# Edge bins packed without padding in a four-layer graph network

### What is the reference?

```python
x = _layernorm(x + _L0_gnn_ref(x, node_vec1, src, dst, edge_attr_4, edge_attr_8, ...))  # messages: tensor product per edge
x = _layernorm(x + _L1_gnn_ref(x, edge_index, W0, b0, ...))  # four graph convolutions
x = _layernorm(x + _L2_gnn_ref(x, src, dst, ...))            # mean over edges, summed by src
x = _layernorm(x + _L3_gnn_ref(x, ..., edge_index))          # attention, softmax over the edges of a dst
# the sparse core of each:
msg = h[src] * norm[:, None]
out = jax.ops.segment_sum(msg, dst, num_segments=n_nodes)
```

### What was edited?

An edge's column is now a full one of its bin or one of the rests: every bin's last, incomplete chunk is packed with the rests of the other bins, and the rests come first. The six passes before attention go over 784 chunks (98 groups). The rests take up to 49 chunks at the head; in those columns the edges are hidden from the one-hot, their gathered rows (or products) are stored to a stash in DRAM, and each bin gets one more item: 128 rows loaded from its rest's start in the stash, multiplied by a one-hot masked to the rest's length, and added. The attention pass keeps 832 slots; their indices and places are loaded during the mean pass by 832 small DMAs of 128 x 2 words. The payload in DRAM is laid out by chunk, not by partition. Bins are ranked by their edge counts with products on TensorE; the 50 indirect DMAs for pads go; the positions are found 8 to 32 columns at a time in the block of the scatter, which waits for them cut by cut. Stores of the layers' tables go out during the pass.

```diff
-NG = 104
+NG = -(-TC // G8)
 NCH = NG * G8
-assert NCH >= (TC * P + NB * (P - 1)) // P
+AG = 104
+ACH = AG * G8
+LEFT = (NT * (P - 1) + TC * P - E) // P
+STASH = -(-(LEFT * P + P) // (G8 // 2 * P)) * 1
+MAXCUT = 32
+CUT = (0, 8, 24, 48) + tuple(range(48 + MAXCUT, TC, MAXCUT)) + (TC,)
...
 def sort_dve(c, s, dve, k, banks):
...
-    by_size(c, s, st, dve)
+    st(dve.tensor_scalar(s.below, s.size_key[0:NB, :], s.key_col, None, ALU.is_gt))
...
-    if k == "dst":
-        pads(c, s, st, dve)
...
-    in_order(c, s, st, dve, k)
-
-    terms = s.terms
-    st(dve.tensor_copy(total, split(pos[:, :])))
-    begins(dve, s, st, k, 0)
-    for b in range(NB):
-        if b + 1 < NB:
-            begins(dve, s, st, k, b + 1)
-        st.wait(but=1 if b + 1 < NB else 0)
-        st(dve.tensor_tensor(total, total, split(terms[b % 3]), ALU.add))
...
+def positions(c, s, dve, k, cut):
+    t, n = CUT[cut], CUT[cut + 1] - CUT[cut]
...
+    st(dve.tensor_tensor(hot, s.binf[:, t:t + n].unsqueeze(2).broadcast_to([P, n, NB]), each(c.iota_b[:, :]),
+                         ALU.is_equal)).wait()
+    st(dve.tensor_tensor(two_, hot, each(s.both[:, :]), ALU.mult))
+    st(dve.tensor_tensor(one_, hot, each(s.base[:, :]), ALU.mult)).wait(but=1)
+    st(dve.tensor_reduce(both, two_, AX.X, ALU.add)).wait(but=1)
+    st(dve.tensor_reduce(low, one_, AX.X, ALU.add)).wait(but=1)
...
 def sort_dst(c, A, s, table):
...
-            for b in range(NB):
-                pool.indirect_dma_start(s.dst_rows, bass.IndirectOffsetOnAxis(ap=s.pad_i[:, b:b + 1], axis=0),
-                                        c.pay[:, 0, 0, :], None).then_inc(s.pads_stored.sem, 16)
...
 def scatter_dst(c, A, s):
...
         def _(dve):
+            for cut in range(NCUTS):
+                positions(c, s, dve, "dst", cut)
+                if cut == EARLY - 1:
+                    ranked(c, s, dve, "dst", 0, (4, 5, 6, 7))
             sort_dve(c, s, dve, "src", (4, 5, 6, 7))
+            ranked(c, s, dve, "src", 1, (4, 5, 6, 7))
+            for cut in range(NCUTS):
+                positions(c, s, dve, "src", cut)
...
+                if q * G8 in CUT:
+                    c.hold(pool, s.located, s.located.n + CUT.index(q * G8) + 1)
...
+ENDS = tuple(LEFT + (k + 1) * (TC - LEFT) // NT for k in range(NT))
+LEFT_AT = tuple(e - 3 for e in ENDS)
...
+def left_hot(c, s, dve, k, of, loaded=0):
...
+    c.nc.vector.tensor_scalar(s.left_hot[:, k % 2, :], c.iota[:, :], c.left_lo[of][:, k, -1:], c.valid[of][:, k:k + 1],
+                              ALU.is_equal, ALU.mult).then_inc(c.left_hot.sem, 1)
+
+def left_product(c, s, pe, k, rows, ahead, loaded=16):
...
+    pe.matmul(c.ps[:, i % ahead, 0:rows.shape[2]], s.left_hot[:, k % 2, :], rows[:, k % 2, :],
+              start=True, stop=True).then_inc(c.mm.sem, 1)
+
+def left_load(c, s, sp, k, rows, begin):
...
+    if k >= 2:
+        sp.wait_ge(c.mm.sem, c.mm.n + left_item(k - 2) + 1)
+    sp.dma_start(rows[:, k % 2, :], s.stash[begin, 0:rows.shape[2]]).then_inc(c.left_loaded[k % 2].sem, 16)
...
 def aggregate(...):
...
         def _(sp):
+            layer.sp(sp)
+            for h in range(STASH):
+                landed = c.gathered[h % (2 * RING)]
+                sp.wait_ge(landed.sem, landed.n + 16 * half_group * (h // (2 * RING) + 1))
+                stash(c, s, sp, h, rows_of_half(c, s, h, used))
...
+            for b in range(NT + late):
+                if b < NT:
+                    left_load(c, s, sp, b, left_rows, begins_of_left(b))
...
+                if b >= late:
+                    layer.store(sp, b - late)
+                if slots:
+                    for g in range(b * SLOTS_EACH, min((b + 1) * SLOTS_EACH, AG)):
+                        load_slots(c, s, sp, g)
```

More of the change, by code:

```diff
@@ L274, in sort_dve @@
     st(dve.tensor_tensor(pos[:, :], s.run[:, :], s.mask[:, :], ALU.add)).wait()
+    sums = c.ps[:, banks[0], :]
+    cols, full, ones_ = s.cols[k], s.nch, c.ones[0:NB, :]
+    count, exc_f, exc_r, rank, f, r, start, end = s.col_i, *(cols[0:NB, i:i + 1] for i in range(7))
     dve.wait_ge(s.summed.sem, s.summed.n + 1)
-    st(dve.tensor_scalar(s.ci[:, :], c.ps[:, banks[0], 0:NB], float(P - 1), None, ALU.add)).wait()
-    st(dve.tensor_scalar(s.cj[:, :], s.ci[:, :], 7, None, ALU.arith_shift_right)).wait()
@@ new lines, in sort_dve @@
+    dve.sem_inc(s.ended.sem, 1)
+    st(dve.tensor_copy(full[:, :], s.cj[:, :])).wait()
+    st(dve.scalar_tensor_tensor(s.base[:, :], full[:, :], -float(P), sums[:, NB:2 * NB], ALU.mult, ALU.add))
+    ranks = c.ps[:, banks[1], :]
+    dve.wait_ge(s.turned.sem, s.turned.n + 1)
+    st(dve.tensor_scalar(c.left[k][:, :], ranks[:, 2 * NB:2 * NB + 1], 1.0 / P, None, ALU.mult)).wait()
+    st(dve.scalar_tensor_tensor(s.inc[:, :], ranks[:, 0:NB], c.left[k][:, 0:1], full[:, :], ALU.add, ALU.add)).wait()
@@ new lines, in ranked @@
+def ranked(c, s, dve, k, turn, banks):
+    cols = s.cols[k]
+    exc_f, exc_r, rank, f, r, start, end = (cols[0:NB, i:i + 1] for i in range(7))
+    st = Steps(dve, c.dve)
+    st(dve.tensor_copy(cols[0:NB, 0:3], c.ps[0:NB, banks[1], 2 * NB + 1:2 * NB + 4])).wait()
+    st(dve.tensor_tensor(start, exc_f, c.left[k][0:NB, :], ALU.add))
+    st(dve.tensor_scalar(s.of_rank, c.iota_b[0:NB, :], rank, None, ALU.is_equal)).wait()
+    st(dve.tensor_tensor(end, start, f, ALU.add))
+    st(dve.tensor_scalar(s.past[0:NB, :], c.iota_c[0:NB, :], start, None, ALU.is_ge)).wait()
+    st(dve.scalar_tensor_tensor(s.past[0:NT, :], c.iota_c[0:NT, :], end[0:NT, :], s.past[0:NT, :], ALU.is_lt,
@@ L308, in sort_dve @@
[L308 to L327, removed]
@@ L379, in end_sort, with end_ranked @@
 def end_sort(s):
-    for x in (s.counted, s.summed, s.ended, s.turned, s.passed, s.binned):
+    for x in (s.counted, s.summed, s.ended, s.turned):
         x.n += 1
+def end_ranked(s):
+    for x in (s.passed, s.binned):
+        x.n += 2
 def fields(c, s, dve, index, place, of_index, of_place):
@@ L495, in sort_dst, with in_slot, after @@
         m.shelf[h].n += 16 * ((ncut + 1 - h) // 2)
-def groups(eng, total, body, ahead=0, per=2):
-    turns = total // per
-    for h in range(per):
-        body(0, h)
-    with eng.Fori(1, turns - (ahead > 0)) as i:
-        for h in range(per):
-            body(i, h)
-    if ahead:
-        for h in range(per):
-            body(turns - 1, h)
-def written_out(total, body, per):
-    for i in range(total // per):
-        for h in range(per):
-            body(i, h)
-def after(i, h, by=1, per=2):
-    if h + by < per:
-        return i, h + by
-    return None if isinstance(i, int) and i == NG // per - 1 else (i + 1, h + by - per)
+def written_out(total, body, per):
+    for q in range(total):
+        body(q // per, q % per)
+def in_slot(r, per, total=NG):
+    return len(range(r, total, per))
+def after(i, h, by=1, per=2, total=NG):
+    q = i * per + h + by
+    return (q // per, q % per) if q < total else None
 def first(i):
@@ L705, in join_src, with item, left_item, done @@
     st(v.tensor_scalar(s.sum_i, s.sum_i, 255, None, ALU.bitwise_and)).wait()
-    st(v.tensor_scalar(c.lo["src"][:, :], s.sum_i, -1.0, None, ALU.add))
+    v.tensor_scalar(c.lo["src"][:, :], s.sum_i, -1.0, None, ALU.add).then_inc(s.joined.sem, 1)
+ENDS = tuple(LEFT + (k + 1) * (TC - LEFT) // NT for k in range(NT))
+LEFT_AT = tuple(e - 3 for e in ENDS)
+def item(t):
+    return t + sum(at < t for at in LEFT_AT)
+def left_item(k):
+    return LEFT_AT[k] + 1 + k
+def done(t):
+    return item(t - 1) + 1
+def all_added(k):
+    return done(ENDS[k])
 def load_bins(c, eng, k, q):
@@ L732, in one_hot, with add_item @@
                               places.broadcast_to([P, G8, P]), ALU.is_equal).then_inc(c.hot_ready.sem, 1)
-def add_chunk(c, dve, q, j, bin_, width, product):
-    dve.wait_ge(c.mm.sem, q * G8 + (c.mm.n + j + 1))
-    if not (first(q) and j == 0):
-        dve.wait_ge(c.added.sem, q * G8 + (c.added.n + j))
+def add_item(c, dve, i, bin_, width, product):
+    dve.wait_ge(c.mm.sem, c.mm.n + i + 1)
+    if i:
+        dve.wait_ge(c.added.sem, c.added.n + i)
     to = c.acc[:, bass.ds(bin_, 1), 0:width]
@@ new lines, with __init__, __call__ @@
+class Begin:
+    def __init__(self, c, k, eng):
+        self.c, self.k, self.eng, self.vals = c, k, eng, {}
+    def __call__(self, k, n=7):
+        if k % n == 0:
+            _, self.vals[k // n] = self.c.nc.values_load_multi_w_load_instructions(
+                self.c.begin[self.k][0:1, k:k + n], engines=[self.eng], min_val=0, max_val=NT * (P - 1),
+                skip_runtime_bounds_check_because="the sort makes them from the counts of the bins")
+        return bass.ds(self.vals[k // n][k % n], P)
@@ new lines, in left_load, with stash @@
+def left_load(c, s, sp, k, rows, begin):
+    if k % 4 == 0:
+        h = c.stashed[k // 4 % (2 * RING)]
+        sp.wait_ge(h.sem, h.n + 16 * (k // 4 // (2 * RING) + 1))
+    if k >= 2:
+        sp.wait_ge(c.mm.sem, c.mm.n + left_item(k - 2) + 1)
```

(138 more changed lines are left out.)

629 lines of the change are left out of this document (304 added, 325 removed).

### Where does the old version spend its time?

How to read it: one execution, slowest core, us unless ns; L and a number is a source line. 1 busy time by engine, 2 the same in 40 slices (tenths; PEclk the granted TensorE clock), 3 DMA queues, 4 the chain that set the end, 5 groups by cost and what they waited for, 6 DMA issues and landing times. The chain is left out here.

```text
span 8929.3 us, 101828 instructions
## 1 busy us (share of the span) xinstructions
PE 5763.8 (65%) x23330; PEld 4016.7 (45%) x23330; DVE 5438.9 (61%) x14749; ACT 3427.1 (38%) x10814; POOL 6384.1 (71%) x6764
## 2 busy tenths in 40 slices
PE   1776747666666666676666676666555555688885
PEld 1443424334344444444444444444444444566664
DVE  8605018888766666666656666444444444688887
ACT  1333327777544443333333333000001111466665
POOL 2677767777677777777767777777777777666664
PEclk6555557777788888989988888777865555677887
DMA  6111123443222223333333333333332222222221
GB/s 82 47 59 55 59 69 110 111 112 111 73 60 59 59 59 86 112 111 111 111 103 111 111 112 104 108 108 109 109 86 56 56 57 56 51 49 49 49 49 39
DMA packets 343667, 720.45 MB, mean 81 GB/s; under 512 B 125173, under 2 KB 180233, under 8 KB 342682
## 3 DMA queue, kind: packets, MB, share of 16 engines
q0 software_dynamic: 252928, 604.47, 25.0%
q1 hardware_dynamic: 89562, 105.99, 4.9%
q10 hardware_dynamic: 576, 3.48, 0.1%
HBM read 616.04 MB, written 97.44 MB: 80 GB/s over the span
## 5 line engine op out<-in xcount | busy, mean ns | idle before, releaser
L742 DVE TENSOR_TENSOR acc<-acc,ps 128x256 f32 (+3 forms) x4992 | 1872.4, 375 | 2035.8 <-PE ps L1635 1648.5
L1635 PE MATMUL ps<-rows,hot 128*128 128x256 f32 (+2 forms) x5824 | 1587.9, 416 | 1414.0 <-DMA rows<-table_gcn,index_dst 542.3
L949 POOL DMA_INDIRECT rows<-table_gcn,index_dst x2080 | 1981.0, 952 | 701.4 <-issue 608.4
L1635 PEld LDWEIGHTS ps<-rows,hot 128*128 128x128 f32 x5824 | 1193.5, 252 | 1826.7 <-issue 815.8
L1529 ACT ACTIVATE ut<-u,fld 128x128 f16<-128x128 f16 x1664 | 575.5, 393 | 1647.5 <-DVE u L1572 1644.2
L949 POOL DMA_INDIRECT rows<-table_gat,index_dst x832 | 785.1, 944 | 376.9 <-issue 240.2
L949 POOL DMA_INDIRECT rows<-table_mean,index_src x832 | 785.4, 944 | 266.4 <-issue 249.3
L949 POOL DMA_INDIRECT rows<-table_lin,index_dst x832 | 785.1, 944 | 261.9 <-issue 248.1
L922 PE MATMUL ps<-prod,hot 128*128 128x257 f32 x1664 | 665.2, 539 | 391.8 <-DVE prod L883 330.0
L1620 PE MATMUL ps<-prod,ut 128*128 128x416 f16 x3328 | 835.4, 380 | 0.0
L949 POOL DMA_INDIRECT hot_v<-table_gcn,index_dst x624 | 592.3, 949 | 190.1 <-issue 180.6
(11 more groups left out here) (348 smaller groups left out, 10366.1 us busy)
## 6 DMA issues: line engine op xcount, KB each, us to landing
fld<-dst_rows SPq DMA_DIRECT2D x104, 544.0 KB, 3.8
rows<-table_gcn,index_dst POOLq DMA_INDIRECT x2080
table_gcn<-acc SPq DMA_DIRECT2D x147, 128.0 KB
rows<-table_lin,index_dst POOLq DMA_INDIRECT x832
rows<-table_mean,index_src POOLq DMA_INDIRECT x832
rows<-table_gat,index_dst POOLq DMA_INDIRECT x832
pay<-table_gcn,index_dst POOLq DMA_INDIRECT x624
hot_v<-table_gcn,index_dst POOLq DMA_INDIRECT x624
```

What stands on the lines that cost most here:

```text
L742: c.nc.vector.tensor_tensor(to, to, product, ALU.add).then_inc(c.added.sem, 1)
L949: pool.indirect_dma_start(to(q, j), None, table, bass.IndirectOffsetOnAxis(ap=c.idx[k][:, t:t + 1], axis=0)).then_inc(c.gathered[q % per]. ...
L1635: pe.matmul(c.ps[:, bank(q, j), 0:used], c.hot[:, r % 2, j, :], row_of(c, s, r, j, used), start=True, stop=True).then_inc(c.mm.sem, 1)
```

### How fast was the old version?

| what | us |
|---|---|
| time of the profiled kernel, median of the runs | 8,934.56 |
| span of the profiled execution | 8,929.3 |
| GpSimd busy | 6,384.1 (71%) |
| TensorE busy | 5,763.8 (65%) |
| VectorE busy | 5,438.9 (61%) |
| ScalarE busy | 3,427.1 (38%) |
| first and last scatter of the payload | 272.1 and 1,280.0 |
| VectorE: positions of dst summed up | 244.1 |
| message pass, first and last gather | 1,302.6 and 2,340.0 |
| four convolution passes, first and last gather | 2,374.2 and 6,601.0 |
| mean pass, first and last gather | 6,615.0 and 7,652.7 |
| attention pass, first and last gather | 7,669.7 and 8,814.7 |

### Did it help?

Change in run time: -3.6%.

The kernel after the change takes 8,619.24 us (median of four runs, 8,604.41 to 8,621.4), against 8,933.4 us before (median of four runs, one more than above), measured on the same chip: a ratio of 0.9643, interval 0.9631 to 0.9656. It is faster by 314 us. The forecast was 8,505 us with a range of 8,440 to 8,600, so the direction was right and the size was not: 114 us of the gain did not arrive.

A forecast was written before the change was run, and what follows sets the result against it. GpSimd was taken to bound the kernel around the change. From 8,934.6 us, 350 for fewer gathers and 100 for the earlier scatter came off and 20 for drag and stash went on: 8,505 us, 8 times in 10 between 8,440 and 8,600.

The forecast's parts named there:

- the plain product 48 x 1.25 us: Six passes before attention: 48 fewer gathers of 1.25 us each, 60 us a pass, 360 us before a deduction for messages.
- the attention pass that was to stay as it is: Attention pass: keeps 832 chunks, so no gain was forecast there.
- The start: Before the scatter: ranks by TensorE and positions found beside the scatter let it start near 172 us, 100 us less.
- The first step that failed: Scatter: position work, some 290 us of VectorE for each key, hidden under 1,009 us; 10 us allowed for drag on GpSimd.
- The second step that failed: Message pass: 50 us gained, not 60, as VectorE is already 87% busy there.
- The allowance of 10 us for the stores and loads of the stash: Passes with rests: stores of 13 half groups and 49 loads a pass, issued a bin ahead, cost 10 us in all.

### Why was the prediction right in direction and wrong in size?

The kernel got 3.6% faster because GpSimd, which issues one indirect gather every 1.25 us, bounds five passes over the edges, and each of these passes lost 48 of its 832 gathers. The four convolution passes got 241 us shorter and the mean pass 58.5 us, where 240 and 60 had been forecast by the plain product 48 x 1.25 us. The 49 extra items a pass, their loads from DRAM, and the 832 small loads beside the mean pass cost nothing there, since TensorE and VectorE were 44 to 73% busy. This part of the reasoning, and the attention pass that was to stay as it is, were right. The gain came out 114 us short of the forecast for one main reason: the position work, moved beside the scatter, made it 112 us longer where 10 us had been allowed. The message pass, 4 us longer instead of 50 us shorter, is the second.

The start was right in kind and came out better. The first scatter was forecast 100 us earlier and came 128 us earlier (144.3 against 272.1 us). Ranking on TensorE and taking the sums of the positions out of the work ahead of the scatter was worth what was said: VectorE goes from the counts to the weights in 7.5 us instead of 109. Some 25 us more came from a part of the change that the forecast had passed over. The edge vectors were loaded in pieces of 16 bytes, which left SyncE's next issue standing for 60 us; with a dense tile alone, put into the kernel before, the first scatter came 24 us earlier and the kernel took 8,912.3 instead of 8,936.3 us. That was luck for the sum: without these 25 us the forecast would have been off by some 140 us.

The first step that failed was "hidden under 1,009 us of scatter; I allow 10 us for its drag on GpSimd". The position work does run under the scatter, and it lengthened it from 1,008 to 1,120 us, so of 128 us gained at the start only 16 were left at its end. The positions are found in cuts of up to 32 columns. Three operations of each cut compare or multiply two operands that both lie in SBUF, and an indirect DMA that GpSimd begins beside one of them takes longer than its 0.96 us: 2.61, 1.56 and 1.43 us beside the three of the cut looked at, and 3.16 us at most. With one operand of each in PSUM (the memory that TensorE's products land in), and nothing else changed, the scatter took 993 us and the kernel 8,491.7 us, 128 us less; with only the first of the three, 59 us less. In both runs the busy time of the scatters fell by as much as the kernel's time. Beside the reductions, which have one input, and beside the same operations with one input in PSUM, the scatters last 0.96 us. The Trainium skill, "GPSIMD Engine Reference", section "Specifications", says that GpSimd shares its SBUF interfaces with VectorE, with contention when a VectorE instruction has two SBUF inputs (or runs in a 2-port mode); it gives no time. The trace agrees, with 2.61 us beside two SBUF inputs and 0.96 us beside one. The forecast named no row for a small drag. The message pass, where VectorE is 87% busy and GpSimd keeps its pace, could seem to show one, but it matches in how busy VectorE is and not in what it reads: there the elementwise operations read one operand from PSUM. The right sign stood in the trace before the change, where a scatter that began beside a comparison of two SBUF operands took 3.22 us.

The second step that failed was the gain of 50 us in the message pass; it got 4 us longer. The forecast saw that VectorE was 87% busy there and took off 10 us for it, but it never priced the 49 rests. Taking 48 chunks away frees VectorE of 48 x 1.08 us = 52 us of work (87.19 us busy over 81 chunks). By an estimate from the rows of 1,600 to 2,250 us, the 49 rests put back 37 us of work, one-hot and addition, and 27 us of waiting before the additions: 64 us, more than was freed, where the forecast had allowed 10. So the pass stopped being GpSimd's: near its end GpSimd issued 74 gathers in 100 us where its own pace is 81, and waited for the products of VectorE that free its slots. With the rests left out of this pass alone, the gathers took 978 us instead of 1,030, the pace was 81 to the end, and the kernel took 45.7 us less. That shows the rests to be the cause; within it, one-hots left out gave back 25.8 us, more than their 16 us of work, and the other 20 us are with the products, the additions and the waits between them on two PSUM banks, which were not told apart. Three other suspects were cleared in runs of their own: the shorter lags of the layer's steps, put into the kernel before, left it at 8,925.9 us against 8,935.0; the payload read in 544-byte rows left it at 8,936.3 us; and ScalarE's new wait of 46.7 us for a transpose, when removed, moved the kernel by 4 us.

The allowance of 10 us for the stores and loads of the stash was not needed anywhere that the traces show: with them kept and only the rests' items left out, the gathers of the message pass ran at GpSimd's own pace, 1.25 us each. The stretch from the last gather of the message pass to the first of the convolutions also grew, from 34.2 to 45.5 us; 7.5 us of this remain without the rests (41.7 us), and their cause is open.

With one operand in PSUM and the one-hots of the rests made by ScalarE, the kernel took 8,469.5 us, below the 8,505 us that had been forecast for the change as it was. The first failed step is mended in it; of the 50 us of the second it has about half, with 1,045.5 us from the first gather of the messages to that of the convolutions against 1,071.6 before the change.

### What carries over to other kernels?

Work of VectorE that is moved beside a long run of GpSimd's indirect DMAs is not free just because VectorE is idle there: look at where each operand lies, and try a small repeated operand in PSUM, where it cost VectorE nothing here (1.81 us against 1.82). A longest time far above the median, as 3,222 against 958 ns before the change, is worth looking up before such a move. When work is taken out of a pass and something smaller is put back per bin, price what is put back for the second busiest engine too, with the wait that it brings, since that engine may become the one that bounds. A new wait in a trace is a suspect, not a cost: the largest one here, 46.7 us, was worth 4.

### What did the runs show of the hardware that was not expected?

An indirect DMA of GpSimd that begins with a VectorE operation on two SBUF operands (128 x 1,600 f32, 1.82 us) lasts 2.61 us instead of 0.96, longer than the operation itself; the next such operation begins 0.04 us after the end of the first. The two indirect DMAs behind it, beside the second and third such operation, last 1.56 and 1.43. Beside a reduction of the same 1,600 elements they last 0.96 us. VectorE's operations last 1.81 to 1.83 us in all these cases.

A load of 1,562 KB in 16-byte pieces took 62 us to land and held the issue of the next DMA of the same queue for 60.19 us; the same bytes in a dense tile landed in 6.3 us and the next issue took 0.43 us. Against that, 832 loads of 128 pieces of 8 bytes, spread over 630 us of the mean pass, didn't slow the gathers (979 us for 784, 1.25 us each, as before); the share of the DMA engines in use was 0.32 with them and the rests' loads, and 0.23 in the kernel before.
